# Degrees in five groups with first-layer inputs made beside them, one batch of records there instead of two, and attention records loaded in the front block

### What is the reference?

```python
h = maximum(layernorm(x), 0)
# three graph convolutions, relu after the first two
def gcn_conv(x, W, b, src, dst, n):
    h = x @ W
    deg = segment_sum(ones, dst, n) + 1.0
    dinv = rsqrt(deg)
    agg = segment_sum(h[src] * (dinv[src] * dinv[dst])[:, None], dst, n)
    return agg + h * (dinv * dinv)[:, None] + b
x = x + conv2(relu(conv1(relu(conv0(h)))))
h = maximum(layernorm(x), 0)
# edge attention, softmax over the edges of one source, then a GRU
lin = h @ W_lin.T + b_lin
s = relu(concat(h[src], edge_attr, h[dst]) @ W_att1.T + b_att1) @ W_att2.T + b_att2
alpha = softmax of s within equal src
msg = segment_sum(alpha * lin[dst], src)
new = gru(h, msg)
out = x + where(node has an edge, new, h)
```

### What does the change do?

The degree sums go to five PSUM regions, one for each group of five node tiles, and each group is signalled by itself. For each group VectorE computes the inverse degree and the scale, ScalarE the root and the node inputs, and VectorE splits group g-1 after scaling group g. One prepare() instead of two stands ahead of this; layer 0 takes four instead of three, and the steps of layer 1 are moved. The first four record loads of the attention (16 pairs) are issued by SP in the front block, after the scatters have landed and before the wait for the stored tables; rec_ring and its semaphores are allocated ahead of both blocks. The row of ones of the gate products is written by ScalarE instead of GpSimd.

```diff
@@ -56,6 +56,10 @@
 BYTES = {F32: 4, I32: 4, BF16: 2, F16: 2}
 
 
+U = 16
+GR = 4
+
+
 class Mem:
 
 
...
@@ -163,13 +167,16 @@
             w_node=mem("w_node", [D + 1, 2 * HW + 4 * D]), w_edge=mem("w_edge", [P, HW], BF16), w2=mem("w_att2_sb", [P, HW]),
             w_hh=mem("w_hh_sb", [D + 1, 3 * D]), we=mem("w_edge_f", [P, HW]), mask=mem("part_mask_sb", [P, 3]),
         )
+        rec_in = [outer.enter_context(nc.semaphore(f"rec_in{k}")) for k in range(U // GR)]
+        old = Mem(nc, adj_end, edges_end)
+        rec = old("rec_ring", [P, 2 * U, REC])
         with ExitStack() as ctx:
-            h = front(nc, ctx, keep, edges, weights, mem.rest(), adj_at, adj_end, adj, x, src, dst, attr, w_gcn, b_gcn, eye, upper,
+            h = front(nc, ctx, keep, edges, weights, rec, rec_in, mem.rest(), adj_at, adj_end, adj, x, src, dst, attr, w_gcn, b_gcn, eye, upper,
                       table, qtable, ptable, w_att1t, b_att1, w_att2, b_att2, w_lint, b_lin, w_iht, b_ih, w_hht, b_hh, part_mask)
         nodes = Mem(nc, adj_at, adj_end)
         gi, acc = nodes("gates_in", [P, NB, 3 * D]), nodes("acc", [P, NB, D + 1])
         with ExitStack() as ctx:
-            edge_attention(nc, ctx, nodes.rest(), Mem(nc, adj_end, edges_end), keep, weights["w_edge"], weights["w2"], weights["w_node"],
+            edge_attention(nc, ctx, nodes.rest(), old, rec, rec_in, keep, weights["w_edge"], weights["w2"], weights["w_node"],
                            h, acc, gi, table, qtable, ptable)
         with ExitStack() as ctx:
             gru(nc, ctx, nodes.rest(), keep, h, gi, weights["w_hh"], acc, out)
...
@@ -321,12 +328,13 @@
             ps_before, ps_total, ps_rank, ps_row = (ranks.enter_context(nc.psum_tensor(n, s, F32)) for n, s in (
                 ("ps_before", [P, NB]), ("ps_total", [P, NB]), ("ps_rank", [P, T]), ("ps_spans", [1, NP])))
         ps_c = [early(f"ps_counts{k}", HC) for k in range(R)]
-    with ExitStack() as degrees:
-        ps_deg, ps_bin = (degrees.enter_context(nc.psum_tensor(n, s, F32)) for n, s in (("ps_deg", [P, NB]), ("ps_pair_bin", [P, 2, HG])))
+    ps_bin = bank("ps_pair_bin", 2 * HG)[:].rearrange("a (k g) -> a k g", k=2)
     ps_agg = [bank(f"ps_agg{k}", 3 * D) for k in range(2)]
     ps_t, ps_o, ps_ht = bank("ps_aggt", P), bank("ps_out", D), bank("ps_node_turned", P)
     ps_aq = [bank(f"ps_node{k}", HW + QL) for k in range(2)]
     ps_a, ps_q = [t[:, 0:HW] for t in ps_aq], [t[:, HW:HW + QL] for t in ps_aq]
+    ps_deg = [t[:, 0:SC] for t in (*ps_aq, ps_ht, ps_o, ps_t)]
+    assert len(ps_deg) == GROUPS
 
     def edge_parts(tile, dram):
         main = LAST_P - LAST_P % 16
...
@@ -345,7 +353,7 @@
     assert E // PAIR == NP - 1
 
     EARLY, FIRST, EVERY = 2, 8, 15
-    BESIDE = (2, 10, 18), (2, 10, 18), (2, 8)
+    BESIDE = (1, 7, 14, 21), (3, 11, 19), (2, 8)
     shared = range(EARLY, EARLY + len(range(FIRST, NP - 4, EVERY)))
 
     def shared_at(i, after):
...
@@ -399,9 +407,12 @@
                 sp.dma_start(qv[:, i, :], target_of(i)).then_inc(stored, 16)
                 sp.wait_ge(kept_p, i + 1)
                 sp.dma_start(ptable[i, :, :], adj[:, i * AC:i * AC + 3 * HW]).then_inc(stored, 16)
-            sp.wait_ge(stored, 2 * 16 * NB)
             for s in range(SLOTS):
                 sp.wait_ge(scattered[s], 16 * BATCH * len(range(s, NBATCH, SLOTS)))
+            tview = table[0:TRASH, :].rearrange("(p t) c -> p t c", t=TT)
+            for k in range(0, U, GR):
+                sp.dma_start(rec[:, 2 * k:2 * (k + GR), :], tview[:, 2 * k:2 * (k + GR), :]).then_inc(rec_in[k // GR], 16)
+            sp.wait_ge(stored, 2 * 16 * NB)
 
         @block.gpsimd
         def _(pool):
...
@@ -496,16 +507,16 @@
                                          bias=1.0, scale=-1.0).then_inc(src_hots, 1)
             act.wait_ge(var_ready, 1)
             nc.scalar.activation(st[:, 2, :], st[:, 1, :], ACT.Sqrt).then_inc(std_ready, 1)
-            act.wait_ge(deg_ready, 1)
-            nc.scalar.activation(keep["dinv"][:, 0:NB], ideg[:], ACT.Sqrt).then_inc(root_ready, 1)
-            act.wait_ge(scaled, 1)
-            for b in range(NB):
-                nc.scalar.activation(h[:, b, :], x_sb[:, b, :], ACT.Relu, scale=st[:, 2, b:b + 1],
-                                     bias=st[:, 1, b:b + 1]).then_inc(h_made, 1)
-                if b % SC == SC - 1:
-                    act.wait_ge(h_made, b + 1)
-                    gs = slice(b + 1 - SC, b + 1)
-                    nc.scalar.activation(h3[0][:, gs, 0, :], h[:, gs, :], ACT.Copy).then_inc(h_high, 1)
+            for g in range(GROUPS):
+                gs = slice(g * SC, (g + 1) * SC)
+                act.wait_ge(deg_ready, g + 1)
+                nc.scalar.activation(keep["dinv"][:, gs], ideg[:, gs], ACT.Sqrt).then_inc(root_ready, 1)
+                act.wait_ge(scaled, g + 1)
+                for b in range(g * SC, (g + 1) * SC):
+                    nc.scalar.activation(h[:, b, :], x_sb[:, b, :], ACT.Relu, scale=st[:, 2, b:b + 1],
+                                         bias=st[:, 1, b:b + 1]).then_inc(h_made, 1)
+                act.wait_ge(h_made, (g + 1) * SC)
+                nc.scalar.activation(h3[0][:, gs, 0, :], h[:, gs, :], ACT.Copy).then_inc(h_high, 1)
 
             def turned_back(m):
                 act.wait_ge(turned, m + 1)
...
@@ -585,11 +596,13 @@
                     count(0).then_inc(far_counted, 1)
                 pe.wait_ge(far_added, (FAR_GROUPS + 1) * NP)
             pe.wait_ge(added, NP)
-            for m in range(NB):
-                for b in range(NB):
-                    last = nc.tensor.matmul(ps_deg[:, m:m + 1], adj[:, b * AC + m * BN:b * AC + m * BN + P], keep["onesb"][:],
-                                            start=(b == 0), stop=(b == NB - 1))
-            last.then_inc(deg_counted, 1)
+            for g in range(GROUPS):
+                for k in range(SC):
+                    m = g * SC + k
+                    for b in range(NB):
+                        last = nc.tensor.matmul(ps_deg[g][:, k:k + 1], adj[:, b * AC + m * BN:b * AC + m * BN + P], keep["onesb"][:],
+                                                start=(b == 0), stop=(b == NB - 1))
+                last.then_inc(deg_counted, 1)
             pe.wait_ge(bins_found, 1)
             for k in range(2):
                 last = nc.tensor.matmul(ps_bin[:, k, :], pair_bin_b[k][0:HG, :], ident[0:HG, 0:HG], start=True, stop=True)
...
@@ -874,18 +887,19 @@
             ch.link(nc.vector.tensor_reduce(var, h[:], AX.X, ALU.add))
             nc.vector.tensor_scalar(var, var, 1.0 / D, EPS, ALU.mult, ALU.add).then_inc(var_ready, 1)
             prepare()
-            prepare()
             v.wait_ge(std_ready, 1)
             ch.link(nc.vector.reciprocal(st[:, 3, :], st[:, 2, :]))
-            v.wait_ge(deg_counted, 1)
-            ch.link(nc.vector.tensor_scalar(ideg[:], ps_deg[:], 1.0, None, ALU.max))
-            nc.vector.reciprocal(ideg[:], ideg[:]).then_inc(deg_ready, 1)
-            v.wait_ge(root_ready, 1)
-            ch.link(nc.vector.tensor_tensor(st[:, 2, :], st[:, 3, :], keep["dinv"][:, 0:NB], ALU.mult))
-            nc.vector.scalar_tensor_tensor(st[:, 1, :], st[:, 0, :], -1.0, st[:, 2, :], ALU.mult, ALU.mult).then_inc(scaled, 1)
-            v.wait_ge(bins_turned, 1)
-            nc.vector.tensor_scalar(keep["bin_all"][:], ps_bin[:].rearrange("a k g -> a (k g)"), float(NB - 1), None, ALU.min)
-            for g in range(GROUPS):
+            def scale_group(g):
+
+                gs = slice(g * SC, (g + 1) * SC)
+                v.wait_ge(deg_counted, g + 1)
+                ch.link(nc.vector.tensor_scalar(ideg[:, gs], ps_deg[g], 1.0, None, ALU.max))
+                nc.vector.reciprocal(ideg[:, gs], ideg[:, gs]).then_inc(deg_ready, 1)
+                v.wait_ge(root_ready, g + 1)
+                ch.link(nc.vector.tensor_tensor(st[:, 2, gs], st[:, 3, gs], keep["dinv"][:, gs], ALU.mult))
+                nc.vector.scalar_tensor_tensor(st[:, 1, gs], st[:, 0, gs], -1.0, st[:, 2, gs], ALU.mult, ALU.mult).then_inc(scaled, 1)
+
+            def split_group(g):
                 gs = slice(g * SC, (g + 1) * SC)
                 part = [h3[0][:, gs, k, :] for k in range(3)]
                 v.wait_ge(h_high, g + 1)
...
@@ -893,6 +907,14 @@
                 ch.link(nc.vector.tensor_copy(part[1], h[:, gs, :]))
                 ch.link(nc.vector.tensor_tensor(part[2], h[:, gs, :], part[1], ALU.subtract))
                 v.sem_inc(finished, SC)
+
+            for g in range(GROUPS):
+                scale_group(g)
+                if g >= 1:
+                    split_group(g - 1)
+            split_group(GROUPS - 1)
+            v.wait_ge(bins_turned, 1)
+            nc.vector.tensor_scalar(keep["bin_all"][:], ps_bin.rearrange("a k g -> a (k g)"), float(NB - 1), None, ALU.min)
 
             def conv_sum(done, m):
                 u = (done + m) % 2
...
@@ -1094,7 +1112,7 @@
                 if i >= U:
                     for k in range(u, u + GR):
```

(15 more changed lines are left out.)

### What did one profiled run look like?

One profiled execution on the slowest core, in us unless ns is written; L12 is line 12 of the kernel. 1 busy time (PEld: TensorE's weight loads), 2 busy tenths in 40 slices (PEclk: granted clock), 3 DMA queues, 4 the chain that ended last, 5 costly groups with the idle time before them and its releaser, 6 DMA issues. The chain is left out here.

```text
span 1277.3 us, 33131 instructions
## 1 busy us (share of the span) xinstructions
PE 1010.3 (79%) x9033; PEld 714.3 (56%) x9033; DVE 1094.9 (86%) x5284; ACT 829.7 (65%) x2576; POOL 870.1 (68%) x909
## 2 busy tenths in 40 slices
PE   1237775777769999999798898988988889988876
PEld 0101110111158889889576676866766667766765
DVE  8979997999956767777589989899799998899956
ACT  5658776687712001023389889799798897898852
POOL 1077777777777777776277777777777777777713
PEclk9856555555558999999679879698599896798855
DMA  9001101011010100022355555555555555555401
GB/s 327 5 21 23 22 19 22 19 23 23 18 28 19 23 19 19 20 60 81 121 145 149 142 143 153 137 150 146 135 149 149 147 145 139 140 149 149 120 16 25
DMA packets 98994, 113.01 MB, mean 88 GB/s; under 512 B 27873, under 2 KB 82940, under 8 KB 98812
## 3 DMA queue, kind: packets, MB, share of 16 engines
q0 software_dynamic: 35584, 56.95, 17.3%
q1 hardware_dynamic: 61436, 45.59, 13.4%
q10 hardware_dynamic: 1792, 8.36, 1.6%
HBM read 89.23 MB, written 21.58 MB: 87 GB/s over the span
## 5 line engine op out<-in xcount | busy, mean ns | idle before, releaser
L1118 POOL DMA_INDIRECT row_ring<-target_rows,rec_ring x464 | 446.6, 962 | 143.5 <-issue 125.6
L428 POOL DMA_INDIRECT edge_records<-record_ring,row_i x416 | 407.8, 980 | 187.6 <-issue 126.2
L363 PE MATMUL ps_counts<-dst_hot,src_hot 128*128 128x500 bf16 x416 | 193.4, 575 | 110.6 <-issue 41.8
L363 PEld LDWEIGHTS ps_counts<-dst_hot,src_hot 128*128 128x128 bf16 x416 | 28.4, 105 | 275.2 <-ACT src_hot L495 190.8
L1213 ACT ACTIVATE by_src<-neg,score 128x128 f32<-128x128 bf16 x464 | 159.9, 392 | 22.7 <-DVE hidden_relu L1282 18.3
L1181 PE MATMUL ps_sum<-row_ring,edge_weight 128*128 128x65 f32 x928 | 173.3, 317 | 0.4
L1205 ACT ACTIVATE turn<-ps_turn 128x512 bf16<-128x512 bf16 x232 | 138.1, 595 | 49.5 <-PE ps_turn L1147 46.9
L1156 PE MATMUL ps_hid<-parts_of_pair,turn 128*128 128x145 bf16 x1392 | 167.7, 251 | 0.1
L790 DVE TENSOR_SCALAR dst_hot<-iota_cols,column_in_window 128x500 bf16<-128x500 f16 x416 | 148.7, 397 | 17.2 <-issue 17.2
L1199 ACT ACTIVATE edge_weight<-by_src,shift 128x128 f32<-128x128 f32 x464 | 157.6, 387 | 0.0
L1265 DVE TENSOR_TENSOR hidden_sum<-ps_hid,row_ring 128x290 f32<-128x290 f32 x232 | 105.0, 453 | 55.4 <-PE ps_hid L1158 41.2
(11 more groups left out here) (255 smaller groups left out, 2143.6 us busy)
## 6 DMA issues: line engine op xcount, KB each, us to landing
parts_of_pair<-source_rows SPq DMA_DIRECT2D x232, 108.8 KB
edge_records<-pad_records ACTq DMA_DIRECT2D x8, 986.0 KB, 12.4
rec_ring<-edge_records SPq DMA_DIRECT2D x58, 136.0 KB
row_ring<-target_rows,rec_ring POOLq DMA_INDIRECT x464
edge_records<-record_ring,row_i POOLq DMA_INDIRECT x416
attr_ring<-in_attr SPq DMA_DIRECT2D x26, 112.0 KB
source_rows<-adjacency SPq DMA_DIRECT2D x25, 108.8 KB
target_rows<-adjacency SPq DMA_DIRECT2D x25, 104.5 KB
```

The lines of the kernel that those rows point to most:

```text
L363: last = nc.tensor.matmul(ps_c[s][:], src_hot[:, s, j, :], dst_hot[:, s, j, :], start=(j == 0), stop=(j == 1))
L428: pool.indirect_dma_start(table[:, :], bass.IndirectOffsetOnAxis(ap=row_i[:, t:t + 1], axis=0), ring[:, j % SLOTS, k, :], None).then_inc(s ...
L1118: pool.indirect_dma_start(rows[:, t, :], None, qtable[:, :], bass.IndirectOffsetOnAxis(ap=rec[:, t, 0:1].bitcast(I32), axis=0)).then_inc(g ...
```

### What were the times without the change?

| | us |
|---|---|
| median of 3 runs | 1281.28 (1280.48 to 1283.3) |
| profiled execution | 1279.29 |
| its span | 1277.3 |
| PE busy | 1010.3 (79%) |
| DVE (VectorE) busy | 1094.9 (86%) |
| ACT (ScalarE) busy | 829.7 (65%) |
| POOL (GpSimd) busy | 870.1 (68%) |
| counting ends, first degree matmul | 354.5 |
| last scatter DMA of GpSimd ends | 600.6 |
| attention block starts | 627.0 |

### What did the forecast say?

VectorE's wait for the scatter was taken to bound the front, GpSimd's gathers the attention. Front -8, batch +1, clock +1.5 and attention -2 sum to -7.5 us, so 1273.8 us, range 1269.5 to 1278.6.

### Did it help?

Run time went down by 0.71%.

| | before | after |
|---|---|---|
| median, us | 1280.92 (1279.37 to 1285.66, 6 runs) | 1273.9 (1265.09 to 1278.28, 6 runs) |
| ratio | | 0.9929, 95% interval 0.9904 to 0.9954 |
| span of the profiled execution, us | 1277.3 | 1271.1 |

The kernel became faster by 0.7% by the ratio: 9.1 us, with an interval from 5.9 to 12.3 us. By the medians it is 7.0 us.

The account below looks back on a forecast made before the run.

Parts of the forecast that it names:

- 8 us less: Front before the first layer: without VectorE's wait for the scatter, groups and last split end near 384, against 391.7.
- about 1 us: Layer 0: cost of moving the batch there, where TensorE is busy 73.4 of 77.3 us.
- 1 to 2 us: Start of the full gathers: cost if the clock is still low after the sparsely spaced groups.
- the end follows: Attention: GpSimd's gathers set the pace, so a first gather some 2 us earlier brings the end forward.
- the 2 us of the early records: Attention: early record loads and GpSimd's memset on ScalarE start the first gather some 2 us earlier.
- The rival that did not come: Clock at 0.5 for five layer-0 gathers, attention's head start lost waiting for ring slots: 1285 us; slower given 0.05.
- Scattering still ends before the layers do: Layers: scattering was expected to finish before them, so the front's 8 us shortening holds.

### Why was the prediction right?

**The outcome and its main cause.** The prediction was 1273.8 us, and the changed kernel took 1273.9. That they agree to 0.1 us is luck: its single executions lie between 1265.1 and 1278.3 us, and the ratio leaves 3 us open to either side. The direction and the mechanism are not luck. What makes it faster is that VectorE no longer waits for the scatter DMAs of an older batch in front of the first layer's inputs. With that second batch moved alone, degrees still in one piece, the first full gather came 6.3 us earlier counted from the first degree matmul, and the kernel ran at 0.9961 of the time before (5.0 us less, interval 2.3 to 7.7; by the medians 1278.65 us beside 1282.07). With batch and groups together the first full gather came 8.7 us earlier and the ratio was 0.993 (9.0 us less); the early record loads on top left it at 0.9929.

**The front: "8 us less".** Right in cause, and near in size. The second batch was held until 375.7 us by DMAs landing, while the degrees had been summed by 371.4. Without it the scaling began at 366.3, beside the degree sums; three of the five groups were summed by then, where the prediction said two. It forecast 3.1 us for a group; it measured 2.80. The last group's gather started 9.1 us earlier, and the first full gather 8.5 us earlier.

**What the prediction did not separate: groups and batch need each other.** The groups alone, with the wait left in, brought the first full gather 4.2 us later than before, and the kernel to 1.0018 of the time (interval 0.9998 to 1.0039). A group costs 2.80 us in this chain, against 2.2 us for a group of activations before, because (by the timeline) ScalarE's root and VectorE's two scaling operations now stand between one group's activations and the next. That is paid back only when the chain can start while TensorE still counts. On top of the moved batch the groups brought 2.3 us more at the first full gather (32.1 to 29.8 us from the first degree). In the whole their share is 4.0 us by the ratios (0.9961 and 0.993), but the two intervals overlap (0.994 to 0.9982 and 0.9906 to 0.9955), so it is shown at the gather and only likely in the whole.

**The price in layer 0: "about 1 us" for the batch, "1 to 2 us" for the clock.** The traces don't settle it. From first to last sum on VectorE the layers took 215.3 us before. With the same code for front and layers they took 219.8 and 215.9 us in two traces of the changed kernel, 215.8 with the record loads put back and 217.0 with the gathers held back: 0.5 to 4.5 us more, 1.8 in the mean. But with the layers' old steps they took 216.6 us in one trace (only the loads moved) and 219.1 in another (only the groups), so traces of unmoved steps differ by 3.8 us themselves. The clock did come up late, as foreseen, but not always: the first full gather took 3.11, 2.68, 2.44 and 2.23 us in these four traces where one at full clock takes 2.24, so 0 to 0.9 us. Part of the 219.8 us was a granted clock of 0.86 over 12 us at the start of layer 2, which the second trace does not have (1.00). A single trace would have put all of it down to the change.

**The attention: "the end follows" its first gather.** The rule is shown: with GpSimd's first gather held back by 9.0 us the kernel took 9.1 us more by the ratios (0.999 against 0.9919 for the changed kernel beside it; 1285.84 and 1276.31 us). The gathers run for 587 to 588 us without a real break in seven of eight traces (590 in the other), so what moves their start moves the end. It is argued from this, and fits the ratios, that the front's gain reaches the end the same way.

**The step that was mis-sized: the 2 us of the early records.** They brought the first gather from 2.8 us behind the attention block's start to 1.0, but the block itself starts about 0.4 us later after the last table store (2.8 to 3.1 us in four traces, 2.4 to 2.7 in four without early loads). By the timeline this is the issuing: the four loads take SyncE 1.8 us between the last store and the wait for it, and before it waited only 1.7 us there. About 1.3 us are left from the last store to the first gather (3.6 to 4.0 us against 4.8 to 5.4). In the whole neither run can show them: with the early records alone the ratio was 0.9995 (0.9973 to 1.0016), and without them but with the rest 0.993 against 0.9929. The loads are issued only behind the last store, so most of their way still lies after it: from issue at 620.6 to the first gather at 624.1, 3.5 us. Put back into the attention block they took 2.4 us (618.21 to 620.59). The Trainium skill, page "DMA: Bandwidth & Descriptors", section "Anatomy of one DMA", gives about 2.0 us for every DMA's fixed part on GpSimd's path, whatever its size. These loads are SyncE's, so the 2.4 us here are near that figure without testing it. The prediction's slip was to count nearly the whole 2.4 us of waiting for the records as gone, and to put the block's later start at nothing.

**The rival that did not come.** The slower outcome rested on head start being lost in waits for ring slots. These waits do not exist: what the traces list under that name are 36 to 49 gaps of at most 0.3 us, the normal gap between two gathers. It rested also on a clock that stays low for five gathers; it was low for part of one at most.

**A condition that did not quite hold.** "Scattering still ends before the layers do" was not quite so. GpSimd's last scatter ended at 600.6 us in the kernel before and between 598.6 and 602.1 in the changed code: it did not move with the front. In the second trace of the changed kernel it ended at 602.1 us, behind the start of the layers' last sum (600.2). It costs nothing yet, since the record loads that wait for it are issued only at 617.5 us there. A front shorter by another 15 us would meet it, an estimate from these two times. Its last scatter:

```profile
601.13 0.97 POOL L439 DMA_INDIRECT edge_records<-record_ring,row_i  x1 [0.30 <-issue]
```

**Sum against sum.** Forecast -8 + 1 + 1.5 - 2 = -7.5. Measured, from the traces: front -8.6 to -8.8 from the first degree, layers +0.5 to +4.5, early records -1.3, together between -9.6 and -5.4. The ratio says -9.1, with an interval of 3 us to either side, and the medians -7.0. The front was put 0.7 us too low and the early records 0.7 us too high; these two errors cancel, by luck, and the price stays open by more than either.

### What carries over to other kernels?

Ahead of a stage's first instruction, look for work that waits on something slower than what the stage needs: here a batch with 2 us of work held a whole stage for 6 us because it stood in VectorE's order ahead of data that was ready. Move that first. Splitting this stage into groups paid only once the scaling could start before the last degrees were there, since each group adds a round trip between engines (0.6 us here). Loads moved across a block border gained 1.3 us and not the whole wait of 2.4: by the timeline they were issued behind the last store that the border waits for, and their issuing delayed it by 0.4 us. A "wait" whose longest instance equals the engine's normal gap is no wait.

### What did the runs show of the hardware?

- At the beginning of layer 2, where TensorE stands idle for 0.7 to 1.1 us between groups of ten matmuls, the granted clock fell to its lower level in four of eight traces, with the old steps of the batches and with the new. In the first trace of the changed kernel it was 0.86 over 12 us (at half speed for about 3.4 us, an estimate from 0.14 x 12 / 0.5), and the first full gather of that layer took 3.13 us instead of 2.23. In the second trace it was 1.00. The idle stretches before it don't tell the two apart; what does stays open.
- The layers took 219.8 and 215.9 us in two traces of the changed kernel at equal code, 4 us apart and about half of the whole effect measured here. The dip explains only a part: with the gathers held back it was there too (0.86), and the layers took 217.0 us.
- What follows the last gather varies as much: from its start to the last sum matmul it took 20.3 us before, 19.3 us after, 17.0 us with the early records alone and 24.7 us with groups and batch but no early records. So in the trace with groups and batch the span is only 3.9 us below that before (1273.4 against 1277.3), while the first gather is 9.3 us earlier (620.59 against 629.87) and the last 8.0 us (1208.6 against 1216.6). Comparing spans of single traces would have misjudged it; the repeated runs did not.
